# Tile marks compared in fp32, and additions and one mark between the dependent joins of a graph kernel

## The diff under test

The source and destination numbers and the ramp that the marks compare them with are fp32 and no longer bf16; the marks themselves stay bf16. In VectorE's program the four additions of the group before stand between the first joins, one after each of the first four; the source mark of the next step is made in two halves, after the fifth and the seventh join; the destination mark follows the last join. The counts of the semaphore `marked` are changed to fit.

```diff
--- before.py
+++ after.py
@@ -811,32 +811,49 @@
                                         per_chunk(edges.weight, i * (2 * GRP) + h * GRP, width),
                                         ALU.mult).then_inc(weighed[h], 1)
 
-            def add(i, h):
+            def add(b, i, h, u):
+
+                at = acc[:, bass.ds(b[u], 1), :]
+                dve.wait_ge(used[h], i + 1)
+                if later(i) or h or u:
+                    dve.wait_ge(added, i * (2 * GU) + (h * GU + u))
+                nc.vector.tensor_tensor(at, at, c.bank[4 + h][:, u * (width + 1):(u + 1) * (width + 1)].rearrange(
+                    "p (a w) -> p a w", a=1), ALU.add).then_inc(added, 1)
+
+            def step(i, h, ni, nh):
+                now, follows = i * 2 + (base + h), later(i) or h
+                if follows:
+                    pi, ph = before(i, h)
+                    b = unit_blocks(nc, dve.engine, edges.block, pi * 2 + ph)
+                weigh(i, h)
+                adj.join_free(dve, now, h, not later(i))
+                if ni is not None:
+                    adj.mark_free(dve, now + 1, not later(i) and h == 0)
+                for k in range(BATCH):
+                    adj.join(dve, now, h, k)
+                    if k < GU and follows:
+                        add(b, pi, ph, k)
+                    if k == GU and ni is not None:
+                        adj.mark(now + 1, nh, 0, 0, BATCH // 2)
+                    if k == GU + 2 and ni is not None:
+                        adj.mark(now + 1, nh, 0, BATCH // 2, BATCH)
+                if ni is not None:
+                    adj.mark(now + 1, nh, 1)
+                    mark(ni, nh)
+
+            def drain(i, h):
                 b = unit_blocks(nc, dve.engine, edges.block, i * 2 + h)
-
-                dve.wait_ge(used[h], i + 1)
-                o = Order(dve, added, i * (2 * GU) + h * GU)
                 for u in range(GU):
-                    at = acc[:, bass.ds(b[u], 1), :]
-                    o.link(nc.vector.tensor_tensor(at, at, c.bank[4 + h][:, u * (width + 1):(u + 1) * (width + 1)].rearrange(
-                        "p (a w) -> p a w", a=1), ALU.add))
-
-            def step(i, h, ni, nh):
-                weigh(i, h)
-                adj.join(dve, i * 2 + (base + h), h, not later(i))
-                if ni is not None:
-
-                    adj.mark(dve, i * 2 + (base + h + 1), nh, not later(i) and h == 0)
-                    mark(ni, nh)
-                if later(i) or h:
-                    add(*before(i, h))
+                    add(b, i, h, u)
 
             if base == 0:
                 adj.clear_first(dve)
             nc.vector.memset(rows[:, :, :, width:width + 1], 1.0)
             mark(0, 0)
-            adj.mark(dve, base, 0, True)
-            pipeline(dve, step, add)
+            adj.mark_free(dve, base, True)
+            adj.mark(base, 0, 0)
+            adj.mark(base, 0, 1)
+            pipeline(dve, step, drain)
 
         @block.tensor
         def _(pe):
@@ -891,11 +908,10 @@
 
     def __init__(self, c, sb, sorted_words, chunk_ends, sd, ds):
         self.c, self.words, self.ends, self.sd, self.ds = c, sorted_words, chunk_ends, sd, ds
-        self.src = sb("adj_src", [P, SLOTS_A], bf16)
-        self.dst = sb("adj_dst", [P, SLOTS_A], bf16)
+        self.src = sb("adj_src", [P, SLOTS_A], fp32)
+        self.dst = sb("adj_dst", [P, SLOTS_A], fp32)
         self.keep = sb("adj_keep", [P, SLOTS_A], fp32)
         self.at = sb("adj_at", [1, SLOTS_A], i32)
-        self.iotab = sb("adj_iota", [P, P], bf16)
 
     def prepare(self, counts, places):
 
@@ -950,7 +966,6 @@
             @block.vector
             def _(dve):
                 o = Order(dve, step)
-                o.link(v.tensor_copy(self.iotab[:, :], c.iota[:, :]))
                 dve.wait_ge(numbered, 2)
                 dve.wait_ge(ended, 16)
                 for q in range(SQ):
@@ -1055,36 +1070,39 @@
     def clear_first(self, dve):
         self.c.nc.vector.memset(self.tile[:, 1, BATCH - 1, :], 0.0).then_inc(self.joined, BATCH)
 
-    def mark(self, dve, a, h, first):
-
-        c, v = self.c, self.c.nc.vector
+    def mark_free(self, dve, a, first):
         if not (first and self.start == 0):
 
             dve.wait_ge(self.made, a - 1)
-        for t, values in enumerate((self.src, self.dst)):
-            last = v.tensor_tensor(self.marks[:, h, t, :, :], same(self.iotab, BATCH),
-                                   values[:, self.batch(a)].rearrange("p (k a) -> p k a", a=1).to_broadcast([P, BATCH, P]),
-                                   ALU.is_equal)
-        last.then_inc(self.marked, 1)
-
-    def join(self, dve, a, h, first):
-
-        c, v = self.c, self.c.nc.vector
+
+    def mark(self, a, h, t, lo=0, hi=BATCH):
+
+        values = (self.src, self.dst)[t]
+        self.c.nc.vector.tensor_tensor(self.marks[:, h, t, lo:hi, :], same(self.c.iota, hi - lo),
+                                       values[:, bass.ds(a * BATCH + lo, hi - lo)].rearrange("p (k a) -> p k a", a=1
+                                                                                  ).to_broadcast([P, hi - lo, P]),
+                                       ALU.is_equal).then_inc(self.marked, hi - lo)
+
+    def join_free(self, dve, a, h, first):
+
         dve.wait_ge(self.made, a + 1)
         self.landed(dve, self.sent, self.before_sent, a, h, first)
         if not (first and self.start == 0):
             dve.wait_ge(self.turned, a - 1)
-        for k in range(BATCH):
-            before = self.tile[:, h, k - 1, :] if k else self.tile[:, 1 - h, BATCH - 1, :]
-            dve.wait_ge(self.joined, a * BATCH + (BATCH + k))
-            v.scalar_tensor_tensor(self.tile[:, h, k, :], before, self.keep[:, bass.ds(a * BATCH + k, 1)],
-                                   c.bank[MADE[k // 4]][:, (k % 4) * P:(k % 4 + 1) * P], ALU.mult, ALU.add
-                                   ).then_inc(self.joined, 1)
+
+    def join(self, dve, a, h, k):
+
+        c = self.c
+        before = self.tile[:, h, k - 1, :] if k else self.tile[:, 1 - h, BATCH - 1, :]
+        dve.wait_ge(self.joined, a * BATCH + (BATCH + k))
+        c.nc.vector.scalar_tensor_tensor(self.tile[:, h, k, :], before, self.keep[:, bass.ds(a * BATCH + k, 1)],
+                                         c.bank[MADE[k // 4]][:, (k % 4) * P:(k % 4 + 1) * P], ALU.mult, ALU.add
+                                         ).then_inc(self.joined, 1)
 
     def products(self, pe, a, h, first):
 
         c, nc = self.c, self.c.nc
-        pe.wait_ge(self.marked, a + 1)
+        pe.wait_ge(self.marked, a * (2 * BATCH) + 2 * BATCH)
         pe.wait_ge(self.joined, a * BATCH + BATCH)
         for k in range(BATCH):
             last = nc.tensor.matmul(c.bank[MADE[k // 4]][:, (k % 4) * P:(k % 4 + 1) * P], self.marks[:, h, 0, k, :],
```

## The program it belongs to

```python
def _rgcn_conv(x, src, dst, edge_type, W_r, W_root, b):
    n, d = x.shape
    r = W_r.shape[0]
    seg = dst * r + edge_type
    msg = x[src]
    agg = jax.ops.segment_sum(msg, seg, num_segments=n * r).reshape(n, r, d)
    cnt = jax.ops.segment_sum(jnp.ones((msg.shape[0],), x.dtype), seg, num_segments=n * r).reshape(n, r, 1)
    mean = agg / jnp.maximum(cnt, 1.0)
    out = jnp.einsum('nrd,rdk->nk', mean, W_r)
    return out + x @ W_root + b

for l in range(2):
    conv = jax.nn.relu(_rgcn_conv(h, src, dst, edge_type, W[l], root[l], bias[l]))
    h = conv + jax.nn.relu(h @ res_W[l] + res_b[l])
```

## Where the time went without the edit

| | before |
|---|---|
| median of 3 runs | 13417.87 us (13407.33 to 13481.48) |
| the profiled execution | 13398.7 us, its span 13396.9 us |
| TensorE busy | 8175.4 us (61%) |
| VectorE busy | 9664.3 us (72%) |
| ScalarE busy | 4031.0 us (30%) |
| GpSimd busy | 3757.0 us (28%) |
| mean granted TensorE clock | 0.693 |

### One profiled run, no edit

How to read it: one execution, slowest core, us unless ns; L and a number is a source line. 1 busy time by engine, 2 the same in 40 slices (tenths; PEclk the granted TensorE clock), 3 DMA queues, 4 the chain that set the end, 5 groups by cost and what they waited for, 6 DMA issues and landing times. The chain is left out here.

```text
span 13396.9 us, 163185 instructions
## 1 busy us (share of the span) xinstructions
PE 8175.4 (61%) x29944; PEld 4802.1 (36%) x29944; DVE 9664.3 (72%) x13122; ACT 4031.0 (30%) x5752; POOL 3757.0 (28%) x3693
## 2 busy tenths in 40 slices
PE   7151366666669766666656736666674666666766
PEld 3121255555544555555542322222221222222232
DVE  4999677777760477777760179999989999996021
ACT  5020111111115311111110016666673666665000
POOL 0000477777750477777730000000000000000000
PEclk9565555555557655555557758888897888888877
DMA  5020355555555555555549735555535555544856
GB/s 235 0 102 0 78 140 140 141 142 140 141 107 217 186 141 141 141 141 141 140 80 287 183 105 148 147 147 148 147 101 160 147 147 147 146 133 172 352 210 274
DMA packets 1927180, 2007.76 MB, mean 150 GB/s; under 512 B 248169, under 2 KB 1657193, under 8 KB 1889185
## 3 DMA queue, kind: packets, MB, share of 16 engines
q1 hardware_dynamic: 1182722, 1603.03, 37.8%
q10 hardware_dynamic: 633024, 285.03, 7.3%
q0 software_dynamic: 111200, 116.88, 5.9%
HBM read 1230.58 MB, written 773.47 MB: 150 GB/s over the span
## 5 line engine op out<-in xcount | busy, mean ns | idle before, releaser
L761 POOL DMA_INDIRECT rpass_G<-relation_products,rpass_ib x3424 | 3637.8, 1062 | 1096.0 <-issue 997.1
L852 PE MATMUL bank<-rpass_rows,rpass_onehot 128*128 128x65 f32 x6848 | 1501.2, 407 | 1132.2 <-DVE rpass_rows L810 1132.2
L852 PEld LDWEIGHTS bank<-rpass_rows,rpass_onehot 128*128 128x128 f32 x6848 | 1428.0, 317 | 1233.3 <-issue 1233.3
L1112 ACT ACTIVATE adj_turned<-quad 128x512 f32<-128x512 f32 x856 | 464.7, 594 | 4295.9 <-PE bank L1101 4266.5
L1904 PE MATMUL bank<-gatasums_L,gata_tab 128*65 128x448 f32 x2744 | 1311.8, 629 | 674.2 <-DVE gatasums_L L1748 673.0
L1904 PE MATMUL bank<-gatbsums_L,gatb_tab 128*65 128x448 f32 x2744 | 1311.1, 629 | 675.4 <-DVE gatbsums_L L1748 674.3
L1080 DVE SCALAR_TENSOR_TENSOR adj_tile<-adj_tile,adj_keep,quad 128x128 f32<-128x128 f32 x3424 | 1185.7, 346 | 441.1 <-DVE adj_tile L1080 51.5
L1101 PE MATMUL quad<-ident,adj_tile 128*128 128x128 f32 x3424 | 840.9, 427 | 493.1 <-DVE adj_tile L1080 493.1
L1904 PEld LDWEIGHTS bank<-gatasums_L,gata_tab 128*65 128x65 f32 x2744 | 403.2, 158 | 1565.7 <-DVE gatasums_L L1748 938.4
L1904 PEld LDWEIGHTS bank<-gatbsums_L,gatb_tab 128*65 128x65 f32 x2744 | 403.1, 158 | 1565.4 <-DVE gatbsums_L L1748 939.1
L1818 ACT ACTIVATE gatbsums_L<-gatbsums_L,gatb_flat 128x896 f32<-128x896 f32 x686 | 708.3, 1033 | 583.2 <-DVE gatbsums_L L1741 583.1
(11 more groups left out here) (454 smaller groups left out, 11211.4 us busy)
## 6 DMA issues: line engine op xcount, KB each, us to landing
adjacency<-adj_tile SPq DMA_DIRECT2D x4280, 64.0 KB
adjacency_turned<-adj_turned ACTq DMA_DIRECT2D x4280, 64.0 KB
sagepass_rows<-adjacency SPq DMA_DIRECT2D x98, 1792.0 KB, 11.5
gatasums_first<-adjacency SPq DMA_DIRECT2D x343, 448.0 KB, 3.6
gatasums_again<-adjacency SPq DMA_DIRECT2D x343, 448.0 KB, 3.4
gatbsums_first<-adjacency SPq DMA_DIRECT2D x343, 448.0 KB, 3.7
gatbsums_again<-adjacency SPq DMA_DIRECT2D x343, 448.0 KB, 3.4
sagepass_rows<-adjacency SPq DMA_DIRECT2D x98, 1344.0 KB, 7.1
```

Of the source, the lines that this page charges most:

```text
L761: nc.gpsimd.indirect_dma_start(G[:, h, k, :], None, table, bass.IndirectOffsetOnAxis(ap=ib[:, slot, h * GRP + k:h * GRP + k + 1], axis=0)) ...
L852: last = nc.tensor.matmul(c.bank[4 + h][:, u * (width + 1):(u + 1) * (width + 1)], onehot[:, h, k, :], rows[:, h, k, :], start=k % UNIT == ...
L1112: nc.scalar.activation(self.turned_tile[:, h, 4 * t:4 * t + n, :].rearrange("p k d -> p (k d)"), c.bank[bank][:, 0:n * P], ACT.Copy).then_ ...
```

## Timing with the edit

Change in run time: -0.63%.

The changed kernel takes 13341.0 us in the median (13289.92 to 13431.41, 8 runs) and the kernel before 13421.31 us (13368.05 to 13481.48, 8 runs); the ratio is 0.9937, 95% interval 0.991 to 0.9964. It is faster by 80 us, not by the 370 us of the prediction, and lies above the predicted range. The profiled execution took 13337.8 us.

The account below looks back on a forecast made before the run. The prediction took GpSimd's gathers to bound the two passes of 428 steps in all. Removing holds of 0.94 us a step was worth 404 us, of which it took 370, giving 13,050 us, range 12,985 to 13,190 us.

Parts of the forecast that it names:

- GpSimd sets the pace: In the two edge passes, GpSimd's eight gathers a step set the time; VectorE must keep up with about 10.15 us a step.
- fp32 operands take the hold from the gathers: In the tile marks, fp32 operands should keep the comparison's length of 1.49 us but free gathers from 1.72 to 0.94 us.
- All holds together are worth 404 us: Gathers in both passes: (1.063 - 0.945) x 8 = 0.94 us a step, 404 us over 428 steps if every hold goes.
- VectorE's own loop is 10.6 us a step and would bind next: VectorE in both passes: it waits 0.55 us a step for gathered rows, so its own loop is near 10.6 us.
- the loop through TensorE: Turns after the last join, then products, then next joins: estimated at 9.8 us a step, just under GpSimd's step.
- Three pieces of marks a step can hit more gathers than two, and make it slower: Tile marks: if writing them as bf16 holds GpSimd, three pieces hit more gathers, about 13,550 us; chance of slower 0.05.
- The additions between the joins save VectorE 0.9 us a step: VectorE's joins and additions: interleaving them shares the waits inside both chains, an estimated 0.9 us less a step.

## Afterwards

### Why the prediction missed: the holds are no matter of type

The main cause: in both passes GpSimd sets the pace with its gathers, and a gather that starts while VectorE runs a two-input operation with both inputs in SBUF is held until that operation ends, whether the inputs are bf16 or fp32. The change made the inputs of the tile marks fp32 but left both of them in SBUF. A step (eight gathers) lost 0.95 us to holds before and 0.74 us after, the mean excess of its gathers over the 0.945 us of an unheld one, from 1700 to 3700 us. The 0.19 us by which the step got shorter (11.18 to 10.99 us), times 428 steps, is 81 us, and 80 us were measured. Over both whole passes of the two traces the holds fell from 402 to 330 us and the passes from 4846.6 to 4778.5 us. What shortened the holds is the new order of VectorE's work: with that order and the old bf16 inputs the kernel took 13352.41 us, 0.9943 of before (0.9923 to 0.9962), as good as with both. With the tile marks and the one-hot of the pass reading from PSUM the ramp 0 to 127 that they compare node numbers with, and all else as in the changed kernel, the hold was 0.02 us, the step 10.27 us and the time 13013.93 us, 3.1% under the kernel before (2.8 to 3.5%).

The hold by the marks (1.684 us for a gather that starts in a source mark, 0.945 us for one that starts in a join) and its absence with the ramp in PSUM (0.94 us) agree with the Trainium skill, page "SBUF — State Buffer", section "Who interferes with whom", which says that a VectorE instruction with two SBUF inputs contends with a GpSimd instruction that reads SBUF, and that one with at most one SBUF input, outside the two-port modes, does not.

Point by point:

- *GpSimd sets the pace.* Right for the kernel before and the one changed. After the change VectorE waited 1.99 us a step for gathered rows, and GpSimd almost never for VectorE (6.7 us in 900). Without holds its pace was 10.27 us a step, and the prediction had 10.15.
- *fp32 operands take the hold from the gathers.* This is the step that failed. With the fp32 operands alone the kernel took 13423.58 us, 0.9992 (0.9974 to 1.001) of before, and a gather in a source mark still took 1.722 us. The prediction rested on one row that seemed to show a gather of 0.94 us beside an fp32 multiplication. That gather started at 3005.30 us and the multiplication at 3005.56: the gather was there first. What overlap shows depends on who started first, and the prediction read only that they overlapped. The trace of before had the answer: six gathers started inside the fp32 one-hot, and took 1.77 us in the mean.
- *All holds together are worth 404 us.* The size was right for what it named: the excess of all 3424 gathers before is 402 us. Without the holds, in the new order, the kernel was 422 us faster than before (13435.73 less 13013.93). Only the change did not remove them.
- *VectorE's own loop is 10.6 us a step and would bind next.* The mechanism was right and the size off. With the holds gone and VectorE's old order kept, the kernel took 13260.9 us at 10.92 us a step, with VectorE binding. So its slack was 0.26 us a step and not 0.55 (11.18 less 10.92). The 0.55 us was all the idle time before the multiplication, and not all of that is a wait for rows: without holds, when the rows were always there in time, 0.37 us a step of idle still stood there in the old order, after the last addition. In the new order it keeps up with 10.27 us a step. The prediction's 9.8 us for the loop through TensorE was not tested further than this.
- *Three pieces of marks a step can hit more gathers than two, and make it slower.* Half right. 1.6 gathers a step started in a half of the source mark (298 in 182 steps), against about 1.0 in the whole one. But each was held less, since only the rest of a 0.82 us half was left and not of a 1.49 us whole: 1.190 against 1.684 us. The excess of these gathers over 0.945 us fell from 132 to 73 us, from 1700 to 3700 us, and that is where the gain comes from. The reason that the prediction gave for this risk, that the marks are written as bf16, does not hold: with the ramp in PSUM they were still written as bf16, and the 512 gathers that started in them took 0.94 us. With the source mark in halves between the joins and the additions left behind them, the kernel took 13261.5 us, 0.989 of before (0.985 to 0.9931). No kernel had the mark whole between the joins, so its halving and its place were not measured apart.
- *The additions between the joins save VectorE 0.9 us a step.* The size was right: with that placement alone the idle time before the first eight joins and the four additions fell from 1.50 to 0.48 us a step (121.4 us in 81 steps, 38.6 us in 80). But VectorE waits for rows, so the time turned into more waiting. The kernel with that placement and fp32 inputs took 13462.44 us, 1.0029 of before (1.0007 to 1.0051), and added to the halved mark it cost about 80 us (13341.0 against 13261.5 us, measured beside different runs of before; as ratios 0.9937 against 0.989). Of the 0.17 us a step between these two traces, 0.11 us is in gathers that start in the multiplication: their excess over 0.945 us is 22.6 us in the changed kernel and 3.4 us with the additions behind, in some 180 steps. The two traces without the halved mark show the same: 22.9 us with the additions between the joins, 3.2 us in the kernel before. A VectorE that is done earlier multiplies the moment the rows land, and in these traces that moment meets the start of a gather more often. That it is this change of phase and nothing else is read from the counts; it was not tried by shifting the multiplication alone. Once the holds are gone the new order as a whole is worth 247 us (13260.9 against 13013.93 us), since then VectorE's loop would bind; how much of that is the additions' part was not separated.

### What to carry to other kernels

When an operation of one engine is long in some places, sort its instances by what the other engine was running at their start, not by what overlaps them; a row in which the short one started first proves nothing. Next to GpSimd gathers that set the pace, give VectorE's long two-input operations one input in PSUM if columns are free (here a constant ramp of 128 columns: 3.1% with the new order, 1.1% with the old one), or cut them into shorter pieces (1.1% for one mark in halves between the joins, the additions left where they were). Work moved off an engine that waits is worth nothing until the engine it waits for is faster, and it can shift what collides with what.

### What the runs showed of the hardware

A held gather ends 0.82 us after the end of the VectorE operation that was running when it started (median in each trace, 0.81 to 0.86 us), whatever was left of that operation beyond 0.12 us, and an unheld one takes 0.94 us in all. So it is held near its beginning. It need not start first to go free: in all eight traces every gather that started up to 0.04 us after the start of the multiplication took 0.94 or 0.95 us, and every one that started 0.05 us or more after it, with 0.2 us of it left, took more than 1.0 us. The index copy that GpSimd makes every second step also got shorter without such operations: 0.37 us in the mean before (89 copies from 1700 to 3700 us), 0.21 us in the changed kernel with the ramp in PSUM (97 copies). The 1280-element mark takes 1.49 us from bf16 inputs, from fp32 inputs and with its ramp in PSUM: neither the type nor PSUM changed its length.
